# A transformer block on one core: one wide mask matmul per batch, and casts, weights and row maxima at other places in the order

## The edit

The mask is copied to partitions 0, 32 and 64 of a cleared buffer of 96 rows, and its high part, low part and high part stand beside the high, high and low part of the scale, so that one matmul of 96 rows does for a batch what three of one row did. ScalarE casts batch 2 and batch 3 before the copies that used to precede them, and TensorE does the masks of batches 2 and 3 before the last rounding transposes. W1 is fetched after the second expert matrices are made, and W2's cast and low part come in slot 2, the latter in four parts. The maxima of batch 0 are transposed, copied and sent in slot 0, to bank 4, without the wait for batch 1's queries. The outputs of slot 1 begin at step 3. The last queries (batch 3) go from the end of slot 1 to slot 2. The ones that stand beside the values in `vaug` are written by VectorE instead of GpSimd. Five idle matmuls ahead of the first query transposes go.

```diff
@@ -45,6 +45,7 @@
 LAG = 7
+FIRST_LAG = 3
 NPROB = 8
@@ -100,10 +101,11 @@
             with ExitStack() as before_units:
-                mask_row = before_units.enter_context(nc.sbuf_tensor("mask_row", [1, B, D], F32))[:]
-                mask_h, mask_l = (before_units.enter_context(nc.sbuf_tensor(n, [1, B, D], F32R))[:] for n in ("mask_h", "mask_l"))
-                mask_scale = before_units.enter_context(nc.sbuf_tensor("mask_scale", [1, P], F32))[:]
-                scale_h, scale_l = (before_units.enter_context(nc.sbuf_tensor(n, [1, P], F32R))[:] for n in ("scale_h", "scale_l"))
+                mask_row = before_units.enter_context(nc.sbuf_tensor("mask_row", [KQ, B, D], F32))[:]
+                mask_parts = before_units.enter_context(nc.sbuf_tensor("mask_parts", [KQ, B, D], F32R))[:]
+                used_row = before_units.enter_context(nc.sbuf_tensor("used_row", [KQ, 1], F32))[:]
+                mask_scale = before_units.enter_context(nc.sbuf_tensor("mask_scale", [KQ, P], F32))[:]
+                scale_parts = before_units.enter_context(nc.sbuf_tensor("scale_parts", [KQ, P], F32R))[:]
                 table_first = before_units.enter_context(nc.sbuf_tensor("table_first", [P, 1], F32))
@@ -212,6 +214,7 @@
         tanh_done, mask_scaled, mask_split, scale_split = sem("tanh_done"), sem("mask_scaled"), sem("mask_split"), sem("scale_split")
+        mask_zero = sem("mask_zero")
         stats = [sem(f"stats{i}") for i in range(4)]
@@ -291,7 +294,7 @@
         def max_bank(b):
-            return (5, 6, 5, 0)[b]
+            return (4, 6, 5, 0)[b]
@@ -309,6 +312,7 @@
         TRANSPOSES2, COPIES2 = (4, 5, 10, 12), (5, 6, 11, 13)
+        TRANSPOSES3, COPIES3 = (6, 8, 10, 12), (7, 9, 11, 13)
@@ -323,7 +327,7 @@
-            return i - LAG if s == 1 else i
+            return i - FIRST_LAG if s == 1 else i
@@ -334,7 +338,9 @@
                 sp.wait_ge(in_ctx[b], 16)
-            sp.dma_start(mask_row, mask.rearrange("b o d -> o b d")).then_inc(in_mask, 16)
+            sp.wait_ge(mask_zero, 1)
+            for n in range(3):
+                sp.dma_start(mask_row[32 * n:32 * n + 1], mask.rearrange("b o d -> o b d")).then_inc(in_mask, 16)
             sp.dma_start(swT_s[:], swT).then_inc(in_sw, 16)
@@ -349,7 +355,7 @@
                     sp.dma_start(kst[HD * k:HD * (k + 1), :, :], kpart[:, part, :, :]).then_inc(key_in, 16)
-            sp.wait_ge(x1_done, B)
+            sp.wait_ge(expert_bd2, 1)
             sp.dma_start(raw_w, W1T.rearrange("p c n -> p (c n)")).then_inc(in_W1, 16)
@@ -422,10 +428,13 @@
                 inverse_std(0, b)
-            pool.wait_ge(in_mask, 16)
-            link(nc.gpsimd.tensor_copy(mask_h, mask_row))
-            nc.gpsimd.tensor_tensor(mask_l, mask_row, mask_h.bitcast(F32), ALU.subtract).then_inc(mask_split, 1)
+                if b == 0:
+                    nc.gpsimd.memset(mask_row, 0.0).then_inc(mask_zero, 1)
+            pool.wait_ge(in_mask, 48)
+            link(nc.gpsimd.tensor_copy(mask_parts, mask_row))
+            nc.gpsimd.tensor_tensor(mask_parts[32:33], mask_row[32:33], mask_parts[32:33].bitcast(F32), ALU.subtract).then_inc(mask_split, 1)
+            pool.wait_ge(mask_split, 1)
             pool.wait_ge(in_b3, 16)
@@ -458,7 +467,6 @@
-            W1_rest(0)
             inverse_std(2, 0)
@@ -467,25 +475,28 @@
                 nc.gpsimd.tensor_tensor(first_parts(t)[:, :, 5, :], first_rest(t), first_parts(t)[:, :, 3, :], ALU.subtract).then_inc(qpart_done, 1)
-            W1_rest(1)
             inverse_std(2, 2)
+            W1_rest(0)
             query_rest(1)
...
             query_low(1)
-            pool.wait_ge(xatt_ps, B)
-            nc.gpsimd.memset(vaug[:, :, :, HD:2 * HD].rearrange("p t h d -> p (t h) d"), 1.0).then_inc(vones_done, 1)
+            W1_rest(1)
             query_rest(2)
...
-            pool.wait_ge(in_W2, 16)
-            pool.wait_ge(W2_high, 1)
-            nc.gpsimd.tensor_tensor(W2_l[:].rearrange("p m n -> p (m n)"), raw_w,
-                                    W2_h[:].rearrange("p m n -> p (m n)").bitcast(F32), ALU.subtract).then_inc(W2_low, 1)
+            def W2_rest(n):
+                m = slice(2 * n, 2 * (n + 1))
+                pool.wait_ge(in_W2, 16)
+                pool.wait_ge(W2_high, 1)
+                nc.gpsimd.tensor_tensor(W2_l[:, m, :].rearrange("p m n -> p (m n)"), raw_w[:, 2 * D * n:2 * D * (n + 1)],
+                                        W2_h[:, m, :].rearrange("p m n -> p (m n)").bitcast(F32), ALU.subtract).then_inc(W2_low, 1)
...
                 for i in range(STEPS):
-                    if s == 1 and i == 10:
-                        query_rest(3)
+                    if s == 2 and i in (8, 11, 14, 17):
+                        W2_rest((i - 8) // 3)
+                    if s == 2 and i == 4:
+                        query_low(3)
                     if 1 <= s <= B and 0 <= output_step(s, i) < H:
@@ -493,7 +504,7 @@
                 if s == 1:
-                    query_low(3)
+                    query_rest(3)
                     block_rows()
@@ -565,12 +576,12 @@
             two_casts(1)
+            two_casts(2)
             qxT_copy(0)
             key_cast(1, 0)
-            two_casts(2)
+            two_casts(3)
             qxT_copy(1)
             key_cast(1, 1)
-            two_casts(3)
             key_cast(2, 0)
@@ -633,11 +644,11 @@
                 expert_gelu(i)
-            act.wait_ge(in_W1, 16)
-            nc.scalar.copy(W1_h[:].rearrange("p c n -> p (c n)"), raw_w).then_inc(W1_high, 1)
             for i in range(4, B * K0):
...
             load_table(ACT.Exp)
+            act.wait_ge(in_W1, 16)
+            nc.scalar.copy(W1_h[:].rearrange("p c n -> p (c n)"), raw_w).then_inc(W1_high, 1)
             act.wait_ge(ones_in, 16)
@@ -657,18 +668,22 @@
             query_copy(1, 1)
-            query_norm(3)
-            query_middle(2)
             query_copy(1, 2)
             query_copy(1, 3)
-            act.wait_ge(in_W2, 16)
-            act.wait_ge(down_ps, B)
-            nc.scalar.copy(W2_h[:].rearrange("p m n -> p (m n)"), raw_w).then_inc(W2_high, 1)
+            query_norm(3)
...
                 for i in range(STEPS):
-                    if s == 1 and i == 9:
+                    if s == 1 and i == 19:
                         query_high(3)
+                    if s == 2 and i == 3:
+                        query_middle(3)
+                    if s == 2 and i in COPIES3:
+                        query_copy(3, COPIES3.index(i))
+                    if s == 2 and i == 5:
+                        act.wait_ge(in_W2, 16)
+                        act.wait_ge(down_ps, B)
+                        nc.scalar.copy(W2_h[:].rearrange("p m n -> p (m n)"), raw_w).then_inc(W2_high, 1)
                     if s == 1 and i in COPIES2:
@@ -681,10 +696,6 @@
                     load_table(ACT.Gelu)
-                if s == 1:
-                    query_middle(3)
-                    for i in range(4):
-                        query_copy(3, i)
                 for m in range(M1):
@@ -739,6 +750,7 @@
             nc.vector.tensor_reduce(expert[:], rt_d[:, 0, :], AX.X, ALU.add)
+            nc.vector.tensor_reduce(used_row, ident[0:KQ, 0:KQ:32], AX.X, ALU.add)
@@ -765,10 +777,10 @@
             dve.wait_ge(fscale_done, 1)
-            nc.vector.tensor_scalar(mask_scale, ones[0:1, :], fscale[0:1, 0:1], fscale[0:1, 1:2], ALU.mult, ALU.mult).then_inc(mask_scaled, 1)
+            nc.vector.tensor_scalar(mask_scale, used_row.broadcast_to((KQ, P)), fscale[0:KQ, 0:1], fscale[0:KQ, 1:2], ALU.mult, ALU.mult).then_inc(mask_scaled, 1)
             dve.wait_ge(mask_scaled, 1)
-            link(nc.vector.tensor_copy(scale_h, mask_scale))
-            nc.vector.tensor_tensor(scale_l, mask_scale, scale_h.bitcast(F32), ALU.subtract).then_inc(scale_split, 1)
+            link(nc.vector.tensor_copy(scale_parts, mask_scale))
+            nc.vector.tensor_tensor(scale_parts[64:65], mask_scale[64:65], scale_parts[64:65].bitcast(F32), ALU.subtract).then_inc(scale_split, 1)
             link(nc.vector.tensor_tensor(deq[:], amaxb[:, 0:1], amaxb[:, 1:2], ALU.mult))
@@ -809,6 +821,8 @@
             ln_apply(x1, 1, B - 1).then_inc(y_last, 1)
+            dve.wait_ge(xatt_ps, B)
+            nc.vector.memset(vaug[:, :, :, HD:2 * HD].rearrange("p t h d -> p (t h) d"), 1.0).then_inc(vones_done, 1)
@@ -900,10 +914,12 @@
                 n = mark(last)
-                if b + 2 < B:
-                    residual_add(b + 2)
+                if b == 1:
+                    residual_add(3)
                 dve.wait_ge(dve_step, n)
                 ln_finish(2, TB * b, TB)
+                if b == 0:
+                    residual_add(2)
@@ -1016,10 +1032,12 @@
                         max_parts(row_end(s, i, 1))
-                    if s == 0 and i == 9:
+                    if s == 0 and i == 7:
                         query_middle(1)
-                    if s == 1 and i == 2:
+                    if s == 0 and i == 12:
```

(22 more changed lines are left out.)

## What the kernel has to compute

```python
x = x + tanh(g_xattn[0]) * L0_xattn(layernorm(x), ctx, mask)        # product in fp8 grid, plus bias
x = x + tanh(g_ffn[0])   * L0_ffn(layernorm(x), ...)                # 2 of 8 experts per batch, then w3
x = x + tanh(g_xattn[1]) * L1_xattn(layernorm(x), ctx, ctx)         # causal, 16 heads of 16
x = x + tanh(g_ffn[1])   * L1_ffn(layernorm(x), Wr, br, W1, W2)     # 4 of 16 blocks per token

def L0_xattn(input, weight, bias):
    x_dq = fp8_quant_dequant(input)     # scale = 448 / max|input| over the whole tensor
    w_dq = fp8_quant_dequant(weight)
    return einsum('bmk,bkn->bmn', x_dq, w_dq) + bias

def L1_xattn(query, key, value):        # chunks of 128 keys, running maximum new_m
    scores = einsum('bhqd,bhkd->bhqk', q, kj) * SCALE   # causal: -inf above the diagonal
    new_m = maximum(m, scores.max(-1)); exp_c = exp(scores - new_m)
    ...                                  # out = sum(exp_c * v) / sum(exp_c)

def L1_ffn(x, Wr, br, W1, W2):
    mask = top 4 of softmax(x @ Wr.T + br)
    h = gelu(einsum('nf,ibf->nib', x, W1b)) * mask
    return einsum('nib,fib->nf', h, W2b)
```

## Where the time went without the edit

| | us |
|---|---|
| median of 3 runs | 221.08 |
| the profiled execution | 221.88 |
| its span | 220.1 |
| TensorE busy | 178.2 (81%) |
| VectorE busy | 139.6 (63%) |
| ScalarE busy | 119.2 (54%) |
| GpSimd busy | 99.2 (45%) |

### One profiled run, no edit

One profiled execution on the slowest core, in us unless ns is written; L12 is line 12 of the kernel. 1 busy time (PEld: TensorE's weight loads), 2 busy tenths in 40 slices (PEclk: granted clock), 3 DMA queues, 4 the chain that ended last, 5 costly groups with the idle time before them and its releaser, 6 DMA issues.

```text
span 220.1 us, 4746 instructions
## 1 busy us (share of the span) xinstructions
PE 178.2 (81%) x1773; PEld 135.9 (62%) x1773; DVE 139.6 (63%) x403; ACT 119.2 (54%) x206; POOL 99.2 (45%) x169
## 2 busy tenths in 40 slices
PE   0069749986899867789668889889996999979994
PEld 0046527663567526555455648778795787968893
DVE  4979595706569797787184985758466243755322
ACT  2696765453765966996684442573636635430220
POOL 7651011300687546495835323663447442650451
PEclk9999965699999996999996999999999699999999
DMA  6786999994000310000000000000100000000001
GB/s 197 218 346 147 112 113 112 111 133 142 4 3 1 132 63 0 5 3 2 5 0 0 3 5 3 1 0 4 31 24 0 3 24 6 20 0 27 25 0 48
DMA packets 6490, 11.42 MB, mean 52 GB/s; under 512 B 1700, under 2 KB 5188, under 8 KB 6085
## 3 DMA queue, kind: packets, MB, share of 16 engines
q1 hardware_dynamic: 5317, 10.08, 22.7%
q10 hardware_dynamic: 1088, 1.05, 1.4%
q0 software_dynamic: 64, 0.00, 0.1%
HBM read 6.74 MB, written 1.05 MB: 35 GB/s over the span
## 4 chain that ended last, share of the span: by engine, by line
PE 53%; DVE 20%; ACT 12%; issue 6%; POOL 4%; DMA 3%; SPq 1%; POOLq 0%; DVEq 0%; ACTq 0%
PE PS L1384 7%; PE PS L1316 5%; PE PS L1377 5%; PE PS L1302 4%; PE PS L1217 3%; DVE negm L916 3%; PE PS L1139 3%; PE PS L1080 3%; PE PS L1350 3%; DVE g_h L1008 2%; PE PS L1057 2%; PE PS L1278 2%; ACT swT_s L630 2%; ACT xn L523 2%; PE PS L1281 2%
## 5 line engine op out<-in xcount | busy, mean ns | idle before, releaser
L679 ACT ACTIVATE prob<-PS 128x384 f32<-128x384 f32 x64 | 28.1, 490 | 21.6 <-PE PS L1303 20.8
L916 DVE TENSOR_REDUCE negm<-PS 128x2 f32<-128x512 f32 (+1 forms) x48 | 31.8, 686 | 10.7 <-PE PS L1281 9.9
L506 POOL TENSOR_TENSOR g_l<-cx,g_h 128x256 fp32r<-128x256 f32 x32 | 23.5, 743 | 32.8 <-DVE g_h L1008 32.8
L392 POOL TENSOR_SCALAR_AFFINE_SELECT prob<-prob 128x256 f32<-128x256 f32 x64 | 24.9, 407 | 24.1 <-ACT prob L679 23.9
L694 ACT ACTIVATE cx<-PS 128x256 f32<-128x256 f32 x32 | 12.3, 384 | 37.2 <-PE PS L1377 26.2
L420 POOL TENSOR_TENSOR rstd<-vare,half_neg 128x2 f32<-128x2 f32 x16 | 11.1, 696 | 26.6 <-DVE vare L717 26.6
L1384 PE MATMUL PS<-W_h,g_h 128*128 128x256 f32 x64 | 20.3, 316 | 2.6 <-ACT cx L694 2.3
L1008 DVE CAST g_h<-cx 128x256 fp32r<-128x256 f32 x32 | 11.0, 350 | 14.7 <-ACT cx L694 14.4
L1278 PE MATMUL PS<-caus_b,ident_b 128*128 128x256 bf16 (+1 forms) x48 | 15.1, 314 | 4.9 <-DVE negm L916 3.8
L1384 PE MATMUL PS<-W_l,g_h 128*128 128x256 f32 x64 | 18.2, 284 | 0.0
L1384 PE MATMUL PS<-W_h,g_l 128*128 128x256 f32 x64 | 18.1, 283 | 0.0
(11 more groups left out here) (205 smaller groups left out, 486.3 us busy)
## 6 DMA issues: line engine op xcount, KB each, us to landing
kst<-prob SPq DMA_DIRECT2D x6, 512.0 KB, 17.1
swT_s<-in_swT SPq DMA_DIRECT2D x1, 2048.0 KB, 7.9
x<-in_W1T SPq DMA_DIRECT2D x1, 1024.0 KB, 13.0
x<-in_W2T SPq DMA_DIRECT2D x1, 1024.0 KB, 4.9
out<-x SPq DMA_DIRECT2D x8, 128.0 KB, 1.8
x<-in_x ACTq DMA_DIRECT2D x2, 256.0 KB, 4.4
x<-in_x SPq DMA_DIRECT2D x2, 256.0 KB, 4.0
cx<-in_ctx SPq DMA_DIRECT2D x2, 256.0 KB, 6.2
```

The costliest lines, as they stand in the source:

```text
L392: return nc.gpsimd.affine_select(out=ap, in_=ap, pattern=pattern, base=base, channel_multiplier=mul, compare_op=op, fill=fill)
L506: nc.gpsimd.tensor_tensor(g_l[:, m, :], gT[:, n % 2, :], g_h[:, m, :].bitcast(F32), ALU.subtract).then_inc(g_low, 1)
L679: nc.scalar.activation(prob[:, u % NPROB, :], PS[:, 3 + u % 2, 0:S + P], ACT.Exp, scale=ATT_SCALE).then_inc(exp_done, 1)
L916: nc.vector.tensor_reduce(to, PS[:, n % 2, :].rearrange("p (h k) -> p h k", k=keys), AX.X, ALU.max, negate=True).then_inc(max_done, 1)
```

## A guess before measuring

TensorE was taken to set the pace in two early stretches, with waits for ScalarE, VectorE and a DMA around them. 221.1 - 4.7 - 1.3 - 4.5 (slot 1's 8 net of slot 2's 3.5) = 210.6 us, range 206.5 to 215.5.

## On the chip

| | before | after |
|---|---|---|
| median of 4 runs, us | 220.79 (218.92 to 221.42) | 233.25 (231.36 to 236.07) |
| the profiled execution | 221.88 | 236.07 |
| its span | 220.1 | 233.8 |
| granted TensorE clock, mean | 0.946 | 0.874 |
| first routing product starts | 46.07 | 41.48 |

What follows compares the result with a forecast made beforehand.

Steps and rivals of the forecast that it cites:

- Masks and casts earlier: Before the routing products: moving casts and masks brings the last residual forward by 4.7 us, after 0.7 for clearing the mask buffer.
- The first six mask matmuls: Early chain of waits, at 18.85 us: two wide matmuls in place of six save about 1.9 us.
- Idle matmuls left out before slot 0: Before slot 0: five idle matmuls less ahead of the query transposes and one residual skipped by x2's statistics, about 1.3 us.
- Maxima sent early: Slot 1: scoring starts about 5 us sooner, and queries leaving the slot's end give some 3 us more, together 8 us.
- Slot 2 takes the moved work: Slot 2: four copies, a middle cast and W2's cast on ScalarE, plus TensorE's transposes, charged 3.5 us.
- a fall of the clock through slot 2: Part of the strongest counter-case: TensorE lacks work, costing 10 us net in slots 1 and 2; 225 us; slower given 0.02.

## Looking back

### Why the prediction was wrong

- **The outcome.** The forecast was 210.6 us, 206.5 to 215.5 us at eight in ten, and measured were 233.25 us, with 0.02 given to slower. The main cause is that the change makes TensorE, which sets the pace, wait anew at three places (a stop of 6.72 us in the routing products where it was 0.61 us, 1.7 us at the start of slot 0, 1.8 us at the start of slot 2), that its clock falls in each of these waits, and that dense work follows at the lower clock: 59 us of the execution ran at it, instead of 24 us. The forecast has none of these three waits. With the old masks, casts and their order, batch 3's queries back in slot 1 and slot 0 filled with idle matmuls, all at once, the time was 225.37 us, so these three parts make 7.9 of the 12.5 us lost. The clock's share is clearest in slot 0. A run that only adds idle matmuls ahead of and in slot 0 raised its clock from 0.57 to 1.00 and cut it from 16.6 to 13.9 us, and the time from 233.25 to 229.14 us. In slot 2 the clock is only a part, and the work moved there is another: with batch 3's queries back at the end of slot 1 the time was 230.26 us, and slot 2 took 26.9 instead of 33.3 us.
- **Masks and casts earlier, forecast 4.7 us.** The mechanism was right, and the size nearly: in the two profiles the last residual starts 4.4 us sooner and the routing products 4.6 us. (The first six mask matmuls were said to save 1.9 us, which the sum leaves out; two take 1.42 us instead of 2.85 for six.) The step that failed is that this gain reaches the end. TensorE stopped for 6.72 us inside the 128 routing products, and the products with w3 began 3.6 us later than before. With the last three 512 KB key copies sent after the routing products the stop was gone, w3 began 8.2 us sooner, and the time was 228.55 us; with the old masks and the old order of casts and masks it was 230.02 us. The profile before held the sign: a stop of 0.61 us at 48.35 us in the same products, in a stretch where the DMA queues are full (share 1.02 in 45 to 50 us). What the end of the stop goes with can be read from the DMA view: the first 16 KB block that the queue of kind instruction moves comes at 45.6 us before and at 47.7 us after, and TensorE goes on 3.3 and 3.2 us later. It is so in all nine traces that have this stop: the block comes at 44.5 to 48.0 us, and 3.1 to 3.5 us later TensorE goes on, whenever it had reached the products. In the tenth, with three key copies held back, the block came at 37.6 us and there was no stop. So reaching those products sooner brings nothing while the block comes late. That TensorE lacked the instructions in it, and that it was held up behind the key copies, is the reading that fits all ten traces; no view names the engine that the block is for. Why it comes 2 us later after the change is not shown.
- **Idle matmuls left out before slot 0, forecast 1.3 us.** From w3 to slot 0 0.65 us were gained. But TensorE then waited 1.7 us, for a row maximum that VectorE made late beside GpSimd's part of W1, which the change had moved there, and slot 0 fell to the lower clock and lost 3.3 us. With idle matmuls in the wait, the maximum came as late, the clock stayed full, and slot 0 took 13.9 us, near the 13.3 us before. The forecast counted idle matmuls as time that can be saved, and did not ask what they hold up. The Trainium skill, "TensorE: Matmul & The Clock Gate", section "HAM oscillation — how this bites in real kernels", tells of a matmul kernel that falls to the lower clock in its waits for DMAs and starts each burst cold. The traces agree in kind, though the wait here is one for VectorE: 0.57 in slot 0 after, and 1.00 with the waits filled. For VectorE, `mneg`, a few elements of the statistics, took 1.61 us beside GpSimd's subtraction, to the end of it, and 0.17 us without it. The Trainium skill, "GPSIMD Engine Reference", section "Specifications", says that GpSimd shares its SBUF interfaces with VectorE, with contention for VectorE's instructions in a 2-port perf mode or with two SBUF inputs. The trace agrees that not every instruction is held up, as an aggregate that ran beside the same subtraction took 0.25 us as elsewhere; which mode `mneg` has no run shows.
- **Maxima sent early, forecast 8 us in slot 1.** Slot 1 gained 2.7 us. The early maxima alone, on the kernel before, gave 220.47 us, a ratio of 0.9993 (0.9947 to 1.0038), and shortened the stretch from slot 1's first row scores to the first hidden product by 1.7 us. The start was nearly as forecast: counted from the slot's first row scores, the scores began at 3.2 us instead of 6.8, 3.6 us sooner of the 5 forecast. The step that failed is that the slot ends sooner by as much, and by 3 us more without batch 3's queries: putting these queries back made slot 1 only 0.6 us longer (20.0 against 19.4 us). Once the wait for the DMA was gone, the same row scores, scores and values filled TensorE, busy for 17.5 of 20 us in slot 1 after, against 18.0 of 22 before. The forecast took the wait out and did not set the slot's remaining work against what was left of it.
- **Slot 2 takes the moved work, charged with 3.5 us.** It cost 9.5 us in the trace of the changed kernel. ScalarE was not short of time in sum: it is busy 15.7 of 33 us there. Its casts and copies (1.04, 1.89 and four of 1.00 us) come in the order of the program between exponentials, and TensorE waits behind them, for 0.88 us up to 124.2 us and for 1.40 us up to 136.3 us. The clock had fallen before the first of them: the last part of batch 3's queries now comes ahead of `block_of` on GpSimd, and TensorE waited 1.8 us for `block_of`, up to 116.8 us. From 117 to 131 us the clock was 0.52, and in 137 to 147 us 0.51. Two other kernels with the same work in slot 2 (the changed one with the waits ahead of it filled, and with the old masks and casts) took 30.0 and 29.6 us for it at a clock of about 0.84, so some 3.5 us of the 9.5 go with the clock (an estimate from these three traces); with the queries out of slot 2 it took 26.9 us at 0.87. These are single traces: the kernel whose waits at the end of slot 1 were filled, and whose slot 2 took 30.0 us, had a median of 233.87 us. The forecast named a fall of the clock through slot 2, as the way to 225 us, and gave it next to no weight.
- **What stays open.** With the old masks and casts, the queries back and slot 0 kept busy, 225.37 us were measured, 4.9 us over the 220.44 us beside it. W2's cast and its low parts in slot 2, the later W1 and the early maxima are what is left of the change. Only the last were tried alone, and cost nothing. The traces point to slot 2, which takes 28.3 us here and 23.6 us with the early maxima alone, but W2's work there was not tried alone. Filling the waits just ahead of slot 2 shortened slot 2 by 3.3 us in a trace and the median not at all (233.87 us).

### What to carry to other kernels

Before taking filler or waits out around TensorE, look in the windows for the clock of the stretch behind, and if the change makes TensorE wait ahead of it, take the lower clock as a rival with a price of its own (here a score matmul took 0.42 instead of 0.27 us, and five idle ones 2.31 instead of 1.25 us). Idle matmuls can be worth more than they cost: 28 more of them made this kernel 4.1 us faster. Before counting a gain in an early stage, look for stops with no releaser ("issue") in TensorE's rows while the DMA queues are full, and for a block of kind instruction in the DMA view some 3 us before the stop ends, since an engine that gets there sooner may only wait longer. Work moved into an engine with idle time still costs if it stands in program order ahead of what another engine waits for.

### What the runs showed of the hardware

TensorE can stop inside a run of products with no wait of the program. The timeline after, of TensorE:

```profile
41.48 2.68 PE L1131 MATMUL PS<-swT_s,yT 128*32 128x64 f32 x106
50.87 0.88 PE L1131 MATMUL PS<-swT_s,yT 128*32 128x64 f32 x22 [6.72 <-issue]
```

and the DMA view in the us in which the first block of kind instruction on queue q8 moved, 47 to 48 us after and then 45 to 46 us before (queue, kind: packets, MB, share):

```profile
q1 hardware_dynamic: 28, 0.06, 61.6%
q8 instruction: 1, 0.02, 11.5%
```

```profile
q1 hardware_dynamic: 30, 0.11, 106.4%
q8 instruction: 1, 0.02, 11.4%
```

The end of the stop follows that block, and not the time at which TensorE arrives (us):

| kernel | routing products reached | first block | stop | goes on | first w3 |
|---|---|---|---|---|---|
| before | 46.07 | 45.6 | 0.61 | 48.97 | 60.46 |
| changed, with the old masks and casts | 44.58 | 45.9 | 2.23 | 49.31 | 62.26 |
| changed | 41.48 | 47.7 | 6.72 | 50.87 | 64.03 |
| changed, three of six 512 KB copies later | 42.10 | 37.6 | none | | 55.79 |

In the last of these a stop of 3.81 us appeared at the place with the new traffic; it ended at 62.56 us, 3.1 us after a block at 59.45 us.

The time of one and the same kernel goes roughly with the granted clock from execution to execution: the changed kernel took 231.36 us at a mean of 0.886, 231.74 at 0.896, 234.75 at 0.880 and 236.07 at 0.874. A long lower-clock stretch can also come and go far from any edit: w3 began at 64.03 us in the changed kernel and at 66.74 us with only slot 1 and 2 edited, with nearly the same stop ahead (6.72 and 6.52 us).
